# Relation attention: three copies from VectorE to ScalarE, and a new order of work on four engines

**Profile.** The page is one execution under the profiler, slowest core; times in us unless marked ns, Lnnn a source line. Parts: engine busy times, 40 slices in busy tenths (PEclk is TensorE's granted clock), DMA queues, the critical chain, the costliest instruction groups (busy, mean ns, idle before and its releaser), DMA issues. The chain is left out here.

```text
span 1926.3 us, 28479 instructions
## 1 busy us (share of the span) xinstructions
PE 1527.3 (79%) x9790; PEld 1111.7 (58%) x9790; DVE 931.7 (48%) x2480; ACT 685.6 (36%) x2089; POOL 624.7 (32%) x606
## 2 busy tenths in 40 slices
PE   4536870899366766648989998999889999999997
PEld 3326750899355655534555555555566677776664
DVE  5633451122178999825777677777513111111242
ACT  2312320121035555524766666666612111111110
POOL 0002234000367778713444444444331500002500
PEclk7667875899777787757998999999879999999998
DMA  2133418799300000028776667766670104450100
GB/s 64 48 96 104 140 54 288 237 341 342 113 8 14 13 13 9 8 61 238 213 208 178 189 191 203 205 198 184 209 213 12 54 19 140 152 153 21 43 14 20
DMA packets 191884, 241.21 MB, mean 125 GB/s; under 512 B 30445, under 2 KB 179032, under 8 KB 191250
## 3 DMA queue, kind: packets, MB, share of 16 engines
q1 hardware_dynamic: 182802, 229.29, 39.1%
q0 software_dynamic: 8960, 10.35, 1.9%
HBM read 172.75 MB, written 69.82 MB: 126 GB/s over the span
## 5 line engine op out<-in xcount | busy, mean ns | idle before, releaser
L1519 POOL TENSOR_TENSOR f_sc<-f_sc,f_mask 112x1500 f32<-112x1500 f32 x64 | 199.0, 3110 | 301.2 <-DVE f_sc L1794 301.2
L1703 ACT ACTIVATE f_sc<-f_sc,f_nmax 112x375 f32<-112x375 f32 x256 | 153.7, 604 | 6.5 <-DVE f_nmax L1802 6.4
L1610 PEld LDWEIGHTS ps<-f_ident,f_sc 112*125 112x125 f32 x768 | 98.3, 196 | 83.1 <-issue 64.8
L2289 DVE TENSOR_TENSOR g_h<-ps,g_sil 128x448 f32<-128x448 f32 x64 | 40.0, 624 | 205.3 <-ACT g_sil L2162 205.3
L1610 PE MATMUL ps<-f_ident,f_sc 112*125 112x112 f32 x768 | 121.4, 297 | 14.1 <-ACT f_sc L1703 7.5
L1794 DVE TENSOR_TENSOR f_sc<-ps,f_rel_in 112x750 f32<-112x750 f32 x128 | 115.4, 932 | 33.7 <-PE ps L1555 33.5
L2162 ACT ACTIVATE g_sil<-ps 128x448 f32<-128x448 f32 x64 | 34.8, 544 | 248.5 <-PE ps L2057 248.5
L1802 DVE CUSTOM_DVE_ANT_0 f_sc<-f_sc,ps 112x375 f32<-112x375 f32 x256 | 122.8, 536 | 0.0
L1696 ACT ACTIVATE f_pt<-ps 125x448 f32<-125x448 f32 x192 | 96.4, 534 | 70.8 <-PE ps L1610 70.4
L1023 POOL TENSOR_TENSOR d_rel<-d_coef,d_rp 112x448 f32<-112x448 f32 x128 | 119.5, 954 | 5.4 <-DVE d_rp L1344 5.4
L2057 PE MATMUL ps<-xt,sg 128*128 128x448 f32 x256 | 108.5, 547 | 0.9 <-ACT g_yd L2178 0.6
(11 more groups left out here) (368 smaller groups left out, 3191.8 us busy)
## 6 DMA issues: line engine op xcount, KB each, us to landing
c_w<-in_L_ffn_W SPq DMA_DIRECT2D x42, 1024.0 KB, 6.1
rel<-f_rel_out SPq DMA_DIRECT2D x64, 658.0 KB, 4.3
f_rel_in<-rel SPq DMA_DIRECT2D x64, 656.2 KB, 6.1
g_rg<-in_L_ffn_rg SPq DMA_DIRECT2D x8, 1024.0 KB, 11.5
g_ru<-in_L_ffn_ru SPq DMA_DIRECT2D x8, 1024.0 KB, 12.6
g_rd<-in_L_ffn_rd SPq DMA_DIRECT2D x8, 1024.0 KB, 10.8
b_ct<-in_ctx_T SPq DMA_DIRECT2D x16, 375.0 KB
b_cr<-in_ctx SPq DMA_DIRECT2D x16, 375.0 KB
```

The lines of the kernel that those rows point to most:

```text
L1519: nc.gpsimd.tensor_tensor(part, part, mask[:, n % 2, :].unsqueeze(1).broadcast_to([S, 4, C]), ALU.mult).then_inc(s["mul"], 1)
L1610: mm = nc.tensor.transpose(ps[0:CP, t, r * S:(r + 1) * S], sc[:, 4 * g + r, c * CP:(c + 1) * CP], ident[:, :])
L1703: op = nc.scalar.activation(sc[:, h, :], sc[:, h, :], ACT.Exp, bias=nmax[:, h:h + 1], scale=-1.0, accum_out=rsum[:, b % 2, head:head + 1])
```

**Old kernel.**

| what | value |
|---|---|
| median of 3 runs | 1925.89 us (1916.01 to 1926.49) |
| the profiled execution | 1928.09 us, span 1926.3 us |
| relation stage, steady part | about 566 to 828 us of the span |
| copy of a turned group by ScalarE (L1205) | 544 ns, 2 for each element |
| copy of the turned reciprocals by ScalarE (L1217) | 357 ns |
| second step of a relation part on GpSimd (L1028) | 1132 ns, 4 for each element |
| bias added to x on GpSimd (L1043) | 724 ns |
| spread of the reciprocals on GpSimd (L1039) | 395 ns |
| reciprocal of the row sums on VectorE (L1265) | 235 ns |
| last normalisation step on VectorE (L1347) | 787 ns mean, 0.40 us where shortest in the timeline |

**Reference program.**

```python
def _L1_attn_ref(hidden_states, Wq, bq, Wk, bk, Wv, bv, Wo, bo, rel_W, rel_b, logical_bias, gate_W, gate_b):
    q, k, v = [(x @ W.T + b_).reshape(b, s, h, hd) for W, b_ in ...]
    attn_scores = jnp.einsum('bihd,bjhd->bhij', q, k) / scale
    li = x @ rel_W[:, :d].T
    lj = x @ rel_W[:, d:].T
    relation_probs = jax.nn.softmax(li[:, :, None, :] + lj[:, None, :, :] + rel_b, axis=-1)
    bias = jnp.einsum('bijk,hk->bhij', relation_probs, logical_bias)
    gate = jnp.transpose(jax.nn.sigmoid(x @ gate_W.T + gate_b), (0, 2, 1))[..., None]
    attn_weights = jax.nn.softmax(attn_scores + gate * bias, axis=-1)
    out = jnp.einsum('bhij,bjhd->bihd', attn_weights, v).reshape(b, s, d)
    return out @ Wo.T + bo

x = _layernorm(x + _L1_attn_ref(x, ...), axis=-1)
```

**Change tried.** The copies of the turned groups 1 and 3 (`drain_turned`) and of the turned rows (`xt`) are taken from VectorE and given to ScalarE: group 1 between the exponentials of groups 2 and 3, group 0 between those of 1 and 2, and `xt` at the end of ScalarE's step. TensorE turns groups 0 and 1 one after the other, puts the relation columns ahead of the turned reciprocals, and turns group 3 ahead of group 2. GpSimd spreads the reciprocals ahead of the first relation part, and each of its two inverse deviations (`rstd`) comes one relation part later. VectorE takes the value side ahead of the four score additions. The arithmetic stays the same.

```diff
@@ -1028,27 +1028,27 @@
                     nc.gpsimd.tensor_tensor(rel0[:, p, r, :, :], rel0[:, p, r, :, :], rel1[:, p, r, :, :], ALU.add).then_inc(s["rel"], 1)
 
                 for n in range(-3, B + 2):
+                    if live(n - 2):
+                        pool.wait_ge(s["rinv"], n - 1)
+                        nc.gpsimd.tensor_copy(rx[:, :].rearrange("p (h d) -> p h d", h=H), rinv[:, :].unsqueeze(2).broadcast_to([S, H, HD])).then_inc(s["rx"], 1)
                     if live(n + 1):
                         pool.wait_ge(s["rp"], n + 2)
                         pool.wait_ge(s["coef"], n + 2)
                         if n >= 1:
                             pool.wait_ge(s["sc"], (n - 1) * Q + Q)
                         relations(n + 1, 0)
-                    if live(n - 2):
-                        pool.wait_ge(s["rinv"], n - 1)
-                        nc.gpsimd.tensor_copy(rx[:, :].rearrange("p (h d) -> p h d", h=H), rinv[:, :].unsqueeze(2).broadcast_to([S, H, HD])).then_inc(s["rx"], 1)
                     if live(n + 1):
                         relations(n + 1, 1)
                     if live(n - 1):
                         nc.gpsimd.tensor_tensor(x[:, (n - 1) % KX, :], x[:, (n - 1) % KX, :], bo[:, :], ALU.add).then_inc(s["h1"], 1)
+                    if live(n + 1):
+                        relations(n + 1, 2)
                     if live(n + 3):
                         rstd(nc, pool, s, n + 4, agg[:, (n + 3) % U, :], mhalf[:, :], ln="l3")
                     if live(n + 1):
-                        relations(n + 1, 2)
+                        relations(n + 1, 3)
                     if live(n - 2):
                         rstd(nc, pool, s, n - 1, agg2[:, (n - 2) % U, :], mhalf[:, :])
-                    if live(n + 1):
-                        relations(n + 1, 3)
 
             @block.tensor
             def _(pe):
@@ -1167,18 +1167,18 @@
                         value_side(n + 2)
                     if live(n - 1):
                         turn_probs(n - 1, 0)
-                    if live(n - 2):
-                        turn_reciprocals(n - 2)
-                    if live(n - 1):
                         turn_probs(n - 1, 1)
                     if live(n + 2):
                         relation_columns(n + 2)
+                    if live(n - 2):
+                        turn_reciprocals(n - 2)
+                    if live(n + 2):
                         key_query(n + 2)
                     if live(n - 2):
                         project_out(n - 2)
                     if live(n - 1):
+                        turn_probs(n - 1, 3)
                         turn_probs(n - 1, 2)
-                        turn_probs(n - 1, 3)
                     if live(n + 1):
                         scores(n + 1)
                     if live(n + 3):
@@ -1199,17 +1199,20 @@
                     op.then_inc(s["prob"], 1)
 
                 def turned(b, g):
-                    act.wait_ge(s["t_act"], 2 * b + g // 2 + 1)
+                    act.wait_ge(s[("t_act", "t_dve")[g % 2]], 2 * b + g // 2 + 1)
                     if g == 0 and b:
                         act.wait_ge(s["pv"], b)
-                    nc.scalar.activation(pt[:, g, :, :], ps[0:S, A_BANK, 0:4 * S].rearrange("p (h s) -> p h s", h=4), ACT.Copy).then_inc(s["pt_act"], 1)
+                    nc.scalar.activation(pt[:, g, :, :], ps[0:S, (A_BANK, V_BANK)[g % 2], 0:4 * S].rearrange("p (h s) -> p h s", h=4), ACT.Copy).then_inc(s[("pt_act", "pt_dve")[g % 2]], 1)
 
                 for n in range(-3, B + 2):
                     if live(n - 1):
                         act.wait_ge(s["shift"], n)
-                        for g in range(Q):
-                            exp(n - 1, g)
+                        exp(n - 1, 0)
+                        exp(n - 1, 1)
                         turned(n - 1, 0)
+                        exp(n - 1, 2)
+                        turned(n - 1, 1)
+                        exp(n - 1, 3)
                     if live(n - 2):
                         act.wait_ge(s["r"], n - 1)
                         if n > 2:
@@ -1229,10 +1232,14 @@
                                                           bias=bqm[:, j, e:e + 1], scale=pms[:, e:e + 1])
                         op.then_inc(s["qm"], 1)
                     if live(n - 1):
+                        turned(n - 1, 3)
                         turned(n - 1, 2)
                     if live(n + 2):
                         act.wait_ge(s["rd"], n + 3)
                         nc.scalar.activation(re[:, n % 2, :, :], rd[:, n % 2, :, :], ACT.Exp).then_inc(s["re"], 1)
+                    if live(n + 3):
+                        act.wait_ge(s["xt"], n + 4)
+                        nc.scalar.activation(xt[:, (n + 3) % U, :, :], ps[:, ROW_BANK, 0:DK * S].rearrange("p (k s) -> p k s", k=DK), ACT.Copy).then_inc(s["xt_sb"], 1)
 
             @block.vector
             def _(dve):
@@ -1251,23 +1258,12 @@
                 dve.wait_ge(s["pm"], 4)
                 dve.wait_ge(s["vzero"], 1)
 
-                def drain_turned(b, g):
-                    dve.wait_ge(s["t_dve"], 2 * b + g // 2 + 1)
-                    if g == 1 and b:
-                        dve.wait_ge(s["pv"], b)
-                    nc.vector.tensor_copy(pt[:, g, :, :], ps[0:S, V_BANK, 0:4 * S].rearrange("p (h s) -> p h s", h=4)).then_inc(s["pt_dve"], 1)
-
                 for n in range(-3, B + 2):
                     c, o, w, y = n, n - 2, n + 2, n + 3
                     p, u = w % 2, w % U
                     if live(o):
                         dve.wait_ge(s["prob"], o * Q + Q)
                         nc.vector.reciprocal(rinv[:, :], rsum[:, o % 2, :]).then_inc(s["rinv"], 1)
-                    if live(c):
-                        dve.wait_ge(s["score"], c + 1)
-                        for r in range(Q):
-                            dve.wait_ge(s["rel"], c * Q + r + 1)
-                            nc.vector.tensor_tensor(sc[:, c % 2, r, :, :], ps[0:S, r, 0:4 * S].rearrange("p (g s) -> p g s", g=Q), rel0[:, c % 2, r, :, :], ALU.add).then_inc(s["sc"], 1)
                     if live(w):
                         dve.wait_ge(s["vside"], w + 1)
                         nc.vector.tensor_tensor(side[:, u, :], ps[0:S, ROW_BANK, D:D + H + 3], bside[:, :], ALU.add).then_inc(s["side"], 1)
@@ -1277,6 +1273,11 @@
                         for e in range(2):
                             op = nc.vector.tensor_tensor(vo[:, e, :, e, :], vp[:, :, e, :], vb[:, :, e, :], ALU.add)
                         op.then_inc(s["v"], 1)
+                    if live(c):
+                        dve.wait_ge(s["score"], c + 1)
+                        for r in range(Q):
+                            dve.wait_ge(s["rel"], c * Q + r + 1)
+                            nc.vector.tensor_tensor(sc[:, c % 2, r, :, :], ps[0:S, r, 0:4 * S].rearrange("p (g s) -> p g s", g=Q), rel0[:, c % 2, r, :, :], ALU.add).then_inc(s["sc"], 1)
                     if live(c):
                         dve.wait_ge(s["sc"], c * Q + Q)
                         nc.vector.tensor_reduce(top[:, c % 2, :].rearrange("p (r g) -> p r g", r=Q), sc[:, c % 2, :, :, :], AX_X, ALU.max, negate=True).then_inc(s["top"], 1)
@@ -1291,8 +1292,6 @@
                         dve.wait_ge(s["rt"], o + 1)
                         dve.wait_ge(s["pv"], o + 1)
                         nc.vector.tensor_tensor(att[:, :, :], ps[:, OUT_BANK, 0:DK * S].rearrange("p (k s) -> p k s", k=DK), rt[:, :, :], ALU.mult).then_inc(s["att"], 1)
-                    if live(n - 1):
-                        drain_turned(n - 1, 1)
                     if live(w):
                         dve.wait_ge(s["lj"], w + 1)
                         nc.vector.tensor_tensor(rl[:, p, :, :], ps[0:S, ROW_BANK, 0:3 * S].rearrange("p (r s) -> p r s", r=3),
@@ -1330,8 +1329,6 @@
                         nc.vector.reciprocal(gt[:, u, :], ge1[:, u, :]).then_inc(s["gt"], 1)
                         dve.wait_ge(s["gt"], w + 1)
                         nc.vector.tensor_tensor(coef[:, u, :, :], lbias[:, :, :], gt[:, u, :].unsqueeze(2).broadcast_to([S, H, 3]), ALU.mult).then_inc(s["coef"], 1)
-                    if live(n - 1):
-                        drain_turned(n - 1, 3)
                     if live(y):
                         dve.wait_ge(s["l3_rstd"], y + 1)
                         nc.vector.tensor_scalar(x[:, y % KX, :], x[:, y % KX, :], agg[:, y % U, 0:1], agg[:, y % U, 3:4], ALU.subtract, ALU.mult).then_inc(s["x3"], 1)
@@ -1345,9 +1342,6 @@
                     if live(o):
                         dve.wait_ge(s["ln_rstd"], o + 1)
                         nc.vector.tensor_scalar(x[:, o % KX, :], x[:, o % KX, :], agg2[:, o % U, 0:1], agg2[:, o % U, 3:4], ALU.subtract, ALU.mult).then_inc(s["x4"], 1)
-                    if live(y):
-                        dve.wait_ge(s["xt"], y + 1)
-                        nc.vector.tensor_copy(xt[:, y % U, :, :], ps[:, ROW_BANK, 0:DK * S].rearrange("p (k s) -> p k s", k=DK)).then_inc(s["xt_sb"], 1)
 
 
```

**Outcome.** Run time went down by 0.86%.

The changed kernel took 1908.46 us (median of 9 runs, 1903.39 to 1913.12); the kernel before took 1926.35 us beside it (9 runs, 1915.57 to 1931.18). The ratio is 0.9914, with a 95% interval from 0.989 to 0.9938. The profiled execution has a span of 1908.6 us, against 1926.3 us.

The account below looks back on a forecast made before the run. VectorE was taken to bound the relation stage, busy 15.1 us of each 17.2 us step. A step of 16.1 us, 1.1 us less for 15 or 16 elements, saves 17 us: 1909 us, between 1893 and 1926 us.

Parts of the forecast that it names:

- the copies as the gain: Relation stage, VectorE: copies of 0.61, 0.61 and 0.38 us leave, 1.6 us for each element, leaving it 13.5 us.
- The loads of the other engines: Relation stage: ScalarE takes about 1.4 us more and stands at 11 us a step; GpSimd had 12.9 us before.
- GpSimd's wait for the first statistics: Relation stage: GpSimd's idle time before its inverse deviations, about 3 us a step, goes, behind another relation part.
- the two loops that were to close at 15 to 15.5 us: Relation stage: one over GpSimd and VectorE, one over ScalarE and VectorE, keep the full 1.6 us from coming.
- the first loop of the prediction: Relation stage: GpSimd's spread, four relation parts, second deviation, then VectorE's last piece and reciprocal, 15 to 15.5 us.
- ScalarE's loop: Relation stage: exponentials, copies, reciprocals, VectorE up to the next rows, and back to ScalarE, about 15.3 us.
- The step length: Relation stage: from one element to the next 16.1 us, so 1.1 us less for 15 or 16 elements.
- The stages behind should pass it on.: Stages after the relation stage: they follow in order and should pass on its 17 us.
- The way to slower: Relation stage: ScalarE's wait for turned rows delays VectorE, 0.7 us more a step, 1937 us; slower by over 0.5%: 0.09.

**Why the prediction was right, and which step of it missed.**

The prediction was 1909 us (1893 to 1926 us); the kernel took 1908.46 us. The total was right, but it is a sum in which two terms missed in opposite ways: the changed stage gave 10.4 us in place of 17 us, and 7.8 us came from a stage of which no line is changed.

**The main cause of the gain.** What the change itself won, 11.1 us in the relation stage (286.8 us in place of 297.9 us), comes from three copies that left VectorE, together with a new order of TensorE or of GpSimd, either of which keeps GpSimd's spread of the reciprocals from holding up TensorE; that VectorE now takes the value side early costs 15.9 us of what could have been won there. VectorE bounded the relation stage before, as the prediction has it: the copies of 0.61, 0.61 and 0.38 us are gone, and VectorE's busy time in ten steady steps fell from 165.2 to 144.9 us, 2.0 us an element. But the copies by themselves brought nothing that can be measured clear of noise: with them alone the kernel took 1917.05 us, ratio 0.9977 (0.9951 to 1.0003). They pay only with an order in which the reciprocals' spread does not hold up TensorE ahead of group 1: with the copies and GpSimd's early spread the ratio is 0.9857, with the copies and TensorE's relation columns ahead of the reciprocals 0.9907, and with the new orders and no copy moved 1.0069, slower. The prediction counted the copies as the gain and the orders as what limits it; it did not see that the copies need one of the orders.

**The loads of the other engines.** ScalarE's was forecast at 11 us a step; it was 108.9 us in ten steps, 10.9 us, and the exponentials kept their 0.38 us. GpSimd's load before was put at 12.9 us a step; the 201.32 us of 262 us that it was read from make 13.2 us. Nothing in the sum hangs on it.

**GpSimd's wait for the first statistics was to go.** It did not: it fell from 32.6 us in 200 us to 17.1 us, still 1.7 us each time. GpSimd, too, is in step with VectorE, which waits for the value side.

**The step that failed: the two loops that were to close at 15 to 15.5 us.** One was to run over GpSimd's relation parts and deviation, VectorE's last piece and reciprocal and GpSimd's spread; the other over ScalarE's exponentials, copies and turned reciprocals and VectorE's pieces up to the next normalised rows. Neither of them set the changed kernel's step, and the one that did was left out. The prediction let the copied rows end on ScalarE, and did not follow them over TensorE's values and value side to VectorE, which the change made take the value side first. That loop has 12.75 us on VectorE, from the value side of one element to the normalised rows, and 4.31 us from the normalised rows back to it, 17.06 us in all, ten times in a row, with a wait of 2.06 us in each. With the value side put back behind the four score additions the wait vanished, the mean step fell from 16.46 to 15.55 us and the kernel to 1896.65 us. There the steady step was 15.73 us, and it was GpSimd's loop of relation parts, deviation, VectorE's last piece, reciprocal and spread: the first loop of the prediction exists and was sized nearly right (15 to 15.5 us), but it was not the longest one in the changed kernel. ScalarE's loop was in no trace seen to set the step.

**The step length and the stage.** 16.1 us were forecast, 16.4 to 16.5 us measured. That the two are near is partly luck: the forecast stands 0.6 us and more above both of its loops, and no term says for what; the mean measured is 15 steps, ten of them of 17.05 or 17.06 us and shorter ones at the ends. So the changed stage gave 11.1 us from its first row maxima on, 10.4 us by the start of the next, and not 17 us.

**"The stages behind should pass it on."** The experts did (520.4 us in place of 519.9 us); the stage between, the relative attention, did not. The relative attention, of which no line is changed, took 542.8 us in place of 550.6 us, and those 7.8 us filled the gap that the missed loop had left. They are no effect that the change can be credited with: over eight traces with the same code in that stage it took between 542.5 and 551.8 us, and the two kernels with the shortest relation stage had the longest. The steady elements of that stage take 31.03 us at a granted clock of 1.00 and 34.24 us at 0.90; what decides how many are long was not settled. Each of these lengths is from one profiled execution, and the unchanged kernel's own times spread from 1914.33 to 1931.74 us, so how much of the difference of the medians comes from that stage is not shown. That the total fell on the forecast is thus partly chance.

**The way to slower.** It was to be ScalarE's wait for the turned rows, passed on to VectorE. That wait is there, 27.6 us in 200 us, and did not reach VectorE, which in that stretch waits 22.6 us for the value side, 2.4 us for TensorE's output projection and not for ScalarE: ScalarE is busy for 10.9 of 17.06 us.

**What to carry to other kernels.**

When a copy moves to an engine that needs it in the middle of its own chain, ask what the producer stands in front of: here group 1 was always turned behind another engine's piece, and only the engine that came to copy it early felt that (4.1 us a step). When an engine's first piece of a step needs the last piece of the step before over another engine, put something in between that is ready; four additions of 2.2 us in all covered a wait of 2.06 us. And cut a changed kernel's time at stages before crediting a change with it: a right total can be two wrong terms.

**What the runs showed of the hardware.**

**VectorE's operations on two SBUF tensors grow beside GpSimd's.** Their shape does not tell which ones grow; in the cases below it is where they fall. The difference of the relation logits (`d_rd`) took 0.51 us in the kernel before (median of 16) and 1.18 us in the changed one; the relation probabilities (`d_rp`) went the other way, from 1.02 us (mean from 600 to 800 us) to 0.39 us. Timeline lines of the kernel before:

```profile
611.28 0.73 POOL L1043 TENSOR_TENSOR d_x<-d_x,d_bo 112x256 f32<-112x256 f32 x1
...
613.08 0.51 DVE L1303 TENSOR_TENSOR d_rd<-d_rl,d_rm 112x336 f32<-112x336 f32 x1
```

and of the changed kernel:

```profile
611.47 1.13 POOL L1028 TENSOR_TENSOR d_rel<-d_rel 112x448 f32<-112x448 f32 x1
...
611.79 1.18 DVE L1302 TENSOR_TENSOR d_rd<-d_rl,d_rm 112x336 f32<-112x336 f32 x1
```

In the first, GpSimd had been idle for about 1 us. In the second, its addition ran until 612.60 us, and VectorE's operation ended at 612.97 us, 0.37 us later, although it had started 0.81 us before the addition's end and takes 0.51 us alone. The Trainium skill ("SBUF — State Buffer", "Who interferes with whom") states that a VectorE instruction with two SBUF inputs contends with a GpSimd instruction that reads SBUF, and that the later one is blocked rather than slowed; these two instances agree with it. Of VectorE's 2.0 us less an element, 1.6 us are the copies; the rest is a balance of such changes in length, -0.6 us on `d_rp` and +0.7 us on `d_rd` among them, and -0.6 and -0.4 us on the two normalisations of `d_x`.

**The stretch at 1.2 GHz in a busy stage.** In the stage behind, TensorE was busy for 91% of the stretch with 0.90 and for 90% of that with 1.00, so its busy share over such a stretch does not tell the two apart. The Trainium skill ("TensorE: Matmul & The Clock Gate", "What's actually happening") states that the granted clock has two levels, 1.2 and 2.4 GHz; 1.00 throughout four elements and 0.90 over three agree with a mixture of the two. Which elements got which is no mark of a kernel: it differed between two executions of the same kernel before.
